# A two-layer decoder on one core: RWKV outputs in banks 6 and 7, first keys ahead of the second output, router's second part behind the heads, mixes in eight pieces

**Profiler page.** How to read it: one execution, slowest core, us unless ns; L and a number is a source line. 1 busy time by engine, 2 the same in 40 slices (tenths; PEclk the granted TensorE clock), 3 DMA queues, 4 the chain that set the end, 5 groups by cost and what they waited for, 6 DMA issues and landing times.

```text
span 1233.2 us, 22854 instructions
## 1 busy us (share of the span) xinstructions
PE 1159.6 (94%) x8404; PEld 961.0 (78%) x8404; DVE 824.4 (67%) x2625; ACT 646.1 (52%) x1363; POOL 154.1 (12%) x189
## 2 busy tenths in 40 slices
PE   7899999999999989999989999988999999999996
PEld 6668887767888767888876788876787878888874
DVE  6725568755657773567874665687788778697663
ACT  3246542246632325554224754276676776958662
POOL 5799506000000000000000000010000000000000
PEclk9999999999999998999999999989988899998998
DMA  9100000100000100000010201120000000001000
GB/s 341 79 18 1 1 2 1 52 18 2 2 1 1 52 19 1 2 1 1 18 36 1 72 2 44 44 69 1 1 18 9 27 10 26 1 27 35 15 12 17
DMA packets 21388, 33.27 MB, mean 27 GB/s; under 512 B 11424, under 2 KB 12192, under 8 KB 20128
## 3 DMA queue, kind: packets, MB, share of 16 engines
q1 hardware_dynamic: 21280, 31.82, 7.7%
HBM read 27.62 MB, written 4.19 MB: 26 GB/s over the span
## 4 chain that ended last, share of the span: by engine, by line
PE 77%; DVE 14%; ACT 6%; issue 2%; DMA 0%; DVEq 0%; SPq 0%; ACTq 0%
PE ps L491 41%; PE ps L747 7%; PE ps L643 4%; PE ps L635 2%; PE ps L633 2%; PE ps L661 2%; PE ps L660 2%; DVE z L1607 2%; DVE arena L1420 2%; DVE arena L1804 2%; PE ps L659 2%; PE ps L599 1%; PE ps L740 1%; PE ps L899 1%; PE ps L506 1%
## 5 line engine op out<-in xcount | busy, mean ns | idle before, releaser
L491 PE MATMUL ps<-wts,arena 128*128 128x256 f32 (+2 forms) x1008 | 198.5, 353 | 17.6 <-DVE arena L1464 6.6
L491 PEld LDWEIGHTS ps<-wts,arena 128*128 128x128 f32 (+1 forms) x1008 | 151.3, 152 | 55.1 <-DVE arena L1464 7.7
L491 PE MATMUL ps<-arena,wts 128*128 128x256 f16 (+1 forms) x1344 | 184.3, 291 | 6.0 <-DVE arena L1420 6.0
L491 PEld LDWEIGHTS ps<-arena,wts 128*128 128x128 f16 (+1 forms) x1344 | 150.5, 113 | 32.5 <-DVE arena L1420 6.0
L1607 DVE SCALAR_TENSOR_TENSOR z<-ps,small,z 128x256 f32<-128x256 f32 x256 | 123.8, 484 | 41.4 <-PE ps L747 26.9
L747 PE MATMUL ps<-wts,pq 128*128 128x256 f32 x512 | 122.3, 384 | 4.8 <-DVE z L1607 4.8
L1218 ACT ACTIVATE pq<-ps 128x512 f32<-128x512 f32 x72 | 43.0, 597 | 149.8 <-PE ps L491 149.4
L1492 DVE CUSTOM_DVE_ANT_0 pq<-ps,mb 128x128 f32<-128x128 f32 x128 | 36.8, 287 | 114.6 <-PE ps L635 113.9
L747 PEld LDWEIGHTS ps<-wts,pq 128*128 128x128 f32 x512 | 93.6, 192 | 17.3 <-issue 3.1
L1088 ACT ACTIVATE arena<-ps 128x512 f32<-128x512 f32 (+2 forms) x112 | 63.8, 580 | 63.1 <-PE ps L491 46.9
L1284 ACT ACT_TABLE_LOAD x70 | 89.8, 1283 | 1.2
(11 more groups left out here) (286 smaller groups left out, 2374.6 us busy)
## 6 DMA issues: line engine op xcount, KB each, us to landing
cT<-in_cT SPq DMA_DIRECT2D x16, 256.0 KB, 2.8
wts<-in_up SPq DMA_DIRECT2D x1, 2304.0 KB, 18.5
wts<-in_down SPq DMA_DIRECT2D x1, 2304.0 KB, 24.0
xT<-in_xT SPq DMA_DIRECT2D x8, 256.0 KB, 4.2
xin<-in_x SPq DMA_DIRECT2D x8, 256.0 KB, 2.9
xmid<-xin SPq DMA_DIRECT2D x8, 256.0 KB, 2.0
wts<-in_w SPq DMA_DIRECT2D x2, 1024.0 KB, 4.8
wts<-in_c SPq DMA_DIRECT2D x16, 128.0 KB, 3.0
```

Of the source, the lines that this page charges most:

```text
L491: ins = mm(out_, l, r, start=(n == 0), stop=(n == len(pairs) - 1))
```

**Timings so far.**

| | before |
|---|---|
| median of 3 runs | 1243.38 us (1233.08 to 1250.18) |
| the profiled execution's own time, and its span | 1234.96 us, 1233.2 us |
| granted TensorE clock, mean of the span | 0.966 of full speed |
| TensorE matmuls busy | 1159.6 us (94%) |
| VectorE busy | 824.4 us (67%) |
| ScalarE busy | 646.1 us (52%) |
| GpSimd busy | 154.1 us (12%) |
| share of the chain that ended last | TensorE 77%, VectorE 14%, ScalarE 6% |

**Task.**

```python
# RWKV, 16 heads of 16
xx = concat([x[:, 1:2], x[:, :-1]], 1) - x
xr, xk, xv, xg = (x + xx * m for m in (mix_r, mix_k, mix_v, mix_g))
r, k, v, g = xr @ W_r.T, xk @ W_k.T, xv @ W_v.T, sigmoid(xg @ W_g.T)
y = scan(r, k, v, decay) * g @ W_o.T          # then layernorm, gamma, beta
# cross attention, 16 heads of 64, keys and values from the context, causal
q, k, v = x @ Wq.T, ctx @ Wk.T, ctx @ Wv.T
out = softmax(q k / 8 + masks) v @ Wo.T + bo
# experts: 2 shared, 16 routed, the best 4 by softmax(x @ router_w.T)
shared + sum(gelu(x @ up[e]) * gate[e] @ down[e] for e in routed)
```

**Patch.** The two RWKV outputs `y` get banks 6 and 7 by name, and no longer take two of the ring. On TensorE the first two of the four key tiles of `s` = 0 go in front of the second output's projection; on VectorE the low halves of the context (`cTl`) go in front of the second gated product. The second part of the router of `s` = 0 (`route2`, 14 small operations on VectorE) moves from step 34 of the heads' pipeline to the first step of the experts, behind `turned_low` and ahead of the shared experts' sum. On ScalarE the evictions of the first two transposed heads go ahead of the exponentials of their steps. The next turn's mixes, computed in two bursts among the experts of `s` = 1 (behind experts 4 and 10), are split into eight pieces, one behind each of the eight pairs of routed experts.

```diff
--- before.py
+++ after.py
@@ -762,11 +762,23 @@
                     if u == len(RUNITS) + 1:
                         if g == 0:
                             eng.wait_ge(*pe.at("W_o"))
-                        rowproj(0, "y", wo, carve_r(0)["ag"], [("ag", 0)])
+                        rowproj(0, "y", wo, carve_r(0)["ag"], [("ag", 0)], 6)
                     if u >= 3 and u % 2:
                         rwkv_mix(*RUNITS[u - 3][0:2])
-                rowproj(1, "y", wo, carve_r(1)["ag"], [("ag", 1)])
                 pe.stage("attn")
+
+                def keys(s, m0, m1):
+                    if g == 0:
+                        colproj(s, "K", wkk, cT[s], [("cT", s)], m0, m1)
+                    else:
+                        colproj3(s, "K", wkh, cTh[s], [("cTl", s), ("halfk",)], m1, m0)
+
+                if g == 0:
+                    eng.wait_ge(*pe.at("wkv"))
+                    eng.wait_ge(*pe.at("rows"))
+                keys(0, 0, 4)
+                rowproj(1, "y", wo, carve_r(1)["ag"], [("ag", 1)], 7)
+                keys(0, 4, AM)
 
                 def queries(s, m0, m1, b=None):
                     if g == 0:
@@ -776,12 +788,8 @@
                         colproj3(s, "Q", wqh, z1h[s], [("zT1", s, "out"), ("halfq",)], m1, m0, b)
 
                 for s in range(NS):
-                    if g == 0:
-                        eng.wait_ge(*pe.at("wkv"))
-                        eng.wait_ge(*pe.at("rows"))
-                        colproj(s, "K", wkk, cT[s], [("cT", s)], 0, AM)
-                    else:
-                        colproj3(s, "K", wkh, cTh[s], [("cTl", s), ("halfk",)], AM)
+                    if s:
+                        keys(s, 0, AM)
                     if s == NS - 1:
                         for s_ in range(NS):
                             mask_bias(s_)
@@ -1203,9 +1211,11 @@
                         moe_in(0)
                     if n < 2:
                         queries(1, 4 + 2 * n)
+                    if n in (3, 4):
+                        attn_pt(n - 3, *UNITS[n - 3])
                     if n < len(UNITS):
                         attn_exp(n, *UNITS[n])
-                    if 0 <= n - 3 < len(UNITS):
+                    if 2 <= n - 3 < len(UNITS):
                         attn_pt(n - 3, *UNITS[n - 3])
                     if n == ROUTE0 + 1:
                         gates(0)
@@ -1408,18 +1418,18 @@
             v.stage("ready")
             V_.memset(tick[:, :], 0.0).then_inc(*v.up())
 
-            def mixes(s):
-                r = carve_r(s)
-                xx, xr, xk, xv, xg = (r[n] for n in ("xx", "xr", "xk", "xv", "xg"))
-                x = xT[s]
+            def shifted(s):
+                xx, x = carve_r(s)["xx"], xT[s]
                 V_.tensor_tensor(xx[:, :, 1:T], x[:, :, 0:T - 1], x[:, :, 1:T], ALU.subtract).then_inc(*v.up())
                 V_.tensor_tensor(xx[:, :, 0:1], x[:, :, 1:2], x[:, :, 0:1], ALU.subtract).then_inc(*v.up())
-                eng.wait_ge(*v.own())
-                for i, (n, dst) in enumerate((("r", xr), ("v", xv), ("k", xk), ("g", xg))):
-                    for k in range(KC):
-                        V_.scalar_tensor_tensor(dst[:, k, :], xx[:, k, :], mix[:, i, k:k + 1], x[:, k, :],
-                                                  ALU.mult, ALU.add).then_inc(
-                            *v.up(("mixed", s, i) if v.turn is None and k == KC - 1 else None))
+
+            def mixed(s, i):
+                r = carve_r(s)
+                dst = r[("xr", "xv", "xk", "xg")[i]]
+                eng.wait_ge(*v.own())
+                for k in range(KC):
+                    V_.scalar_tensor_tensor(dst[:, k, :], r["xx"][:, k, :], mix[:, i, k:k + 1], xT[s][:, k, :],
+                                              ALU.mult, ALU.add).then_inc(*v.up(("mixed", s, i) if k and v.turn is None else None))
 
             def rwkv_evict(s):
                 x = carve_r(s)
@@ -1610,7 +1620,9 @@
 
             for s in range(NS):
                 eng.wait_ge(*v.at("first", s))
-                mixes(s)
+                shifted(s)
+                for i in range(4):
+                    mixed(s, i)
                 v.mark(("mixed_x", s))
             V_.memset(t1e[:, :, :], 0.0).then_inc(*v.up())
             eng.wait_ge(*v.at("powers"))
@@ -1630,11 +1642,11 @@
                     rwkv_heads(u)
                     if u == 5:
                         rwkv_out(0)
-                rwkv_out(1)
                 for s in range(NS) if g else ():
                     eng.wait_ge(*v.at("cTh", s))
                     V_.tensor_tensor(cTh[s][:, 1], cT[s][:, :, :], cTh[s][:, 0], ALU.subtract).then_inc(
                         *v.up(("cTl", s)))
+                rwkv_out(1)
                 if g == 0:
                     eng.wait_ge(*v.at("rows"))
                     eng.wait_ge(*v.at("W_o"))
@@ -1688,14 +1700,13 @@
                         ln_apply(0, "ln_2", z2[0], z2[0], ("z2", 0))
                     if n == ROUTE0:
                         route(0)
-                    if n == ROUTE0 + 2:
-                        route2(0)
                 v.stage("moe")
                 for s in range(NS):
                     for e in range(0, NE, 2):
                         if e == 0 and s == 0:
                             for m in range(6, AM, 2):
                                 turned_low(1, m)
+                            route2(0)
                         if e == 0:
                             eng.wait_ge(*v.at("shared", s))
                             V_.tensor_tensor(z[s][:, :, :], psv(("shared", s)).rearrange("p (t c) -> p t c", t=TT),
@@ -1703,12 +1714,15 @@
                         else:
                             for j in range(2):
                                 gated(s, e + j)
-                        if s == 1 and e in (4, 10) and g < TURNS - 1:
-
-                            s_ = (4, 10).index(e)
-                            eng.wait_ge(*v.at("xT", s_))
-                            mixes(s_)
-                            v.mark(("mixed_x", s_))
+                        if s == 1 and 2 <= e < 18 and g < TURNS - 1:
+
+                            s_, i = (e // 2 - 1) // 4, (e // 2 - 1) % 4
+                            if i == 0:
+                                eng.wait_ge(*v.at("xT", s_))
+                                shifted(s_)
+                            mixed(s_, i)
+                            if i == 3:
+                                v.mark(("mixed_x", s_))
                         if s == 0:
                             if e == 0:
                                 eng.wait_ge(*v.at("halfo" if g else "halfq"))
```

**Forecast.** TensorE was taken to bound the kernel, busy 1159.6 of 1233.2 us. The terms 6 + 5 + 2.1 + 3.5 + 2 - 2 gave about 16.6 us, of which 14 were kept: 1229 us, range 1215 to 1243.

**After the run.** Run time went down by 2.8%.

| | before | after |
|---|---|---|
| median | 1238.66 us (6 runs, 1233.08 to 1250.18) | 1204.04 us (6 runs, 1199.37 to 1213.29) |
| ratio, 95% interval | | 0.9719 (0.9658 to 0.978) |
| the profiled execution's own time, and its span | 1234.96 us, 1233.2 us | 1206.69 us, 1205.0 us |
| granted clock, mean of the span | 0.966 | 0.967 |
| layer 0, first projection to layer 1 | 798.2 us | 761.5 us |

What follows compares the result with a forecast made beforehand.

Steps and rivals of the forecast that it cites:

- the transposes' wait for the layer norm in the first turn: TensorE's 2.7 us wait in the first turn probably grows by about 2 us, the second output coming behind two key tiles.
- each gain is a wait of TensorE, priced at what it lasts: Whole change: it only reorders, moving work into gaps, so each gain is a TensorE wait that ends; sum about 16.6 us.
- router's second part behind the heads: VectorE, last head's normalization: moving the router into VectorE's idle time ends TensorE's 7.2 us wait in four turns; counted 6 us.
- first keys ahead of the second output: Second output projection: the first keys fill TensorE's 6.6 us wait for the gated product; counted 5 us.
- mixes in eight pieces: Experts' banks: the mixes' burst of eight operations costs TensorE 4.8 us, of which pieces should return 3.5 us.
- ScalarE's order: First two transposed heads: earlier evictions win back perhaps 2 of 6.1 us, as the following exponentials move back by as much.
- outputs in banks of their own: Banks 6 and 7: later keys or values no longer wait for the layer norm to empty them, 2.1 us in three turns.
- The discount: Whole kernel: some of the about 16.6 us returns as other waits and layer 1 does not change, so 14 us kept.
- 73.6 us of idle time bounds the gain: TensorE, whole kernel: busy 1159.6 of 1233.2 us, so 73.6 us of idle time is all that any reordering can win.

**Why the prediction was wrong.**

The prediction said 1229 us, range 1215 to 1243, and gave faster by over 2% a chance of 0.1. Measured are 1204.04 us, 34.6 less than before, where 14 were forecast. Of the 25 us by which the time was missed, 4.7 are the kernel before, whose median of 3 runs had been 1243.38 us and is 1238.66 over 6; the other 20.6 are the sum. The direction and most places were right: each wait that the moves were to shorten ended or shrank. One that was to grow, the transposes' wait for the layer norm in the first turn, did not. The later layer, whose program is the same, took 437.4 us in the profile after and 429.1 before, within what it varied by.

**The step that failed: each gain is a wait of TensorE, priced at what it lasts.** The main cause of the measured outcome is that VectorE and ScalarE hold TensorE up far less in layer 0, and that some of these holds had cost twice: the wait itself and, behind it, a stretch of TensorE at half clock. Layer 0 fell from 798.2 to 761.5 us, by 36.6. TensorE's idle time in it fell by 23.8 us (41.2 to 17.4). The other 12.9 us are busy time: the same multiplies went faster. In the kernel before, the granted clock was under 1.0 in layer 0 for a loss of 11.9 us; after the change it lost nothing. A second execution of the kernel before had 43.5 us of idle time and lost 6.7 to the clock. So the waits are worth 24 to 26 us, where the forecast summed them to 16.6, and the clock 7 to 12 us, for which the forecast held no term, though the windows of the profile before show it at 0.5 right behind TensorE's idle time. What neither accounts for is 1.0 us, and 3.4 against the second execution.

That the clock's loss belongs to the waits is shown for the last turned heads, not only argued: in the kernel before, with nothing moved, idle multiplies that keep TensorE busy through two of the waits (that one, and the one for the first transposed heads) made it faster, by a ratio of 0.9937 (0.9903 to 0.9971). In turns 1 to 3 TensorE waits some 2 to 3 us for the normalization of the last heads, in the kernel before and in the changed kernel with the router's second part put back. Where it stood idle there, the clock fell 8 times of 10; where the wait was bridged, 0 times of 5. For the mixes' bursts and the gated product it rests on the place of the falls, right behind those waits. What stays open is a stretch of nearly 14 us at half clock in one turn of the kernel before, 6.9 us of the 11.9: it began behind a wait of 1.3 us for the first transposed heads, and neither the second execution of that kernel nor the changed kernel with that wait put back showed it.

On this the Trainium skill ("TensorE: Matmul & The Clock Gate", "What's actually happening") says that the array's clock is passed at one of two rates, 1.2 or 2.4 GHz, and that idle time takes it to the lower one. The traces agree: windows inside such a stretch read 0.50, all others 1.00 but for those that straddle a change.

**The terms of the sum**, each against the changed kernel with that one part undone (layer 0, one execution each):

| part | forecast, us | measured, us | of it TensorE idle | of it clock |
|---|---|---|---|---|
| router's second part behind the heads | 6 | 11.1 | 7.5 | 3.4 |
| first keys ahead of the second output | 5 | 9.9 | 6.5 | 1.7 |
| mixes in eight pieces | 3.5 | 10.4 | 5.9 | 3.4 |
| ScalarE's order | 2 | 3.0 | 2.7 | 0 |
| outputs in banks of their own | 2.1 | 1.0 | 1.3 | 0 |
| transposes' wait in the first turn | -2 | 0 | 0 | 0 |
| sum | 16.6 | 35.4 | 23.9 | 8.5 |

The measured parts add up to 35.4 of the 36.6 us, and their idle time to 23.9 of the 23.8, so no large part is missing; single executions, whose first turn alone varied by 3.9 us, don't settle less than that for one part. Beside the clock, the largest miss is the mixes, 5.9 us of idle time against 3.5: with the other changes in, two bursts hold TensorE for 6.7 us (6.2 in the second execution of the kernel before), and the forecast took part of the 4.8 of one profile. The router's part and the first keys are 1.5 us above their terms. The transposes' wait stayed at 2.7 us; it was not shown why the later second output does not lengthen it. The first keys' 9.9 hold 1.1 us of turn 0's first projections, which no edit touched, so 8.8 is the better figure for them, 1.7 of it clock.

**What was left out, and mattered little.** The first output's bank had been one that still held the heads' scores, and TensorE waited 5.7 us for them in the kernel before; the forecast priced only the 2.1 us of the layer norm. The row of that wait in the profile before (us in total, times, longest us):

```profile
PE ps L491 <- DVE pq L1451: 5.7, 4, 1.4
```

That looks like the missing term, but with the outputs alone put back into the ring the kernel took 1204.08 us, the same as changed, and layer 0 grew by 1.0 us. That wait came back with 5.1 us, and four small ones that the changed kernel has, 3.9 us together, went.

**The discount.** 2.6 us were taken off for waits that would return elsewhere. New waits did come, 0.6 to 1.6 us each, but they are within the measured sum. And the statement that 73.6 us of idle time bounds the gain left out that a busy TensorE can be a slow one.

**What to carry to other kernels.**

Where TensorE bounds the kernel, read the granted clock in windows of one or two microseconds behind each of its waits before pricing them: here a wait of about 2 us often cost another 1.7. A cheap way to tell the two apart is to bridge the wait with multiplies whose result is overwritten; what that alone wins is the clock's part. And undo one part at a time from the finished kernel, comparing stretches of the trace rather than whole times: layer 1's length moved by 11 us between executions, as much as the largest part is worth.

**What was not expected of the hardware.**

The granted clock fell to 0.50 behind waits of only 1.3 to 2.9 us, with TensorE busy on either side. Of the 15 such falls in layer 0 over the ten traces 13 cost 1.7 us each, one 3.4 and one 6.9; in the middle of the longest TensorE was busy for 8.00 of 8 us at 0.50. The same wait of 2.1 us in the same place left the clock alone in one turn and halved it in another of the same execution, and in a second execution of the same kernel it did so in all three turns.
